# Zeros and copies in pieces, gathers without empty slots, and another order at the end of a routed feed-forward kernel

**Trace summary.** The page is one execution under the profiler, slowest core; times in us unless marked ns, Lnnn a source line. Parts: engine busy times, 40 slices in busy tenths (PEclk is TensorE's granted clock), DMA queues, the critical chain, the costliest instruction groups (busy, mean ns, idle before and its releaser), DMA issues.

```text
span 593.4 us, 7724 instructions
## 1 busy us (share of the span) xinstructions
PE 443.5 (75%) x2428; PEld 366.8 (62%) x2428; DVE 408.8 (69%) x735; ACT 351.9 (59%) x532; POOL 214.1 (36%) x178
## 2 busy tenths in 40 slices
PE   0030369378879898799868989899899999897870
PEld 0020256256558775677757878788787798795750
DVE  5960968999899997987865766666576667672010
ACT  5730547476657746654656877778587788783000
POOL 4000000000020000200234788888778788872440
PEclk9995679688888998899997999999899999999895
DMA  8498221031214130401859999999999999988686
GB/s 251 149 401 247 70 72 36 20 109 53 91 39 96 49 105 19 77 0 54 312 105 255 229 285 312 292 302 271 295 251 300 300 307 318 269 168 259 139 162 133
DMA packets 39035, 106.85 MB, mean 180 GB/s; under 512 B 5089, under 2 KB 5217, under 8 KB 38177
## 3 DMA queue, kind: packets, MB, share of 16 engines
q0 software_dynamic: 17200, 42.21, 34.3%
q1 hardware_dynamic: 19216, 60.04, 28.8%
q10 hardware_dynamic: 2592, 4.28, 1.9%
HBM read 72.70 MB, written 38.01 MB: 187 GB/s over the span
## 4 chain that ended last, share of the span: by engine, by line
PE 31%; DVE 24%; DMA 21%; issue 9%; ACT 5%; SPq 4%; POOL 3%; ACTq 0%; DVEq 0%; POOLq 0%
DMA flat_or_gathered<-token_rows,t_gather 12%; PE bank L366 9%; PE bank L367 9%; PE bank L368 9%; DMA work<-kT 4%; DVE work L890 4%; DMA out_rows<-y,t_scatter 4%; PE bank L490 3%; DVE work L887 2%; DVE work L911 2%; SPq L333 2%; DVE h_lo L935 2%; DMA half_sum<-y,t_scatter 2%; DVE work L903 2%; DVE work L839 2%
## 5 line engine op out<-in xcount | busy, mean ns | idle before, releaser
L1173 POOL DMA_DIRECT2D token_rows<-r_weight x4 | 3.4, 838 | 274.9 <-DVE r_weight L1040 274.9
L1239 POOL DMA_INDIRECT flat_or_gathered<-token_rows,t_gather x64 | 67.6, 1057 | 27.6 <-issue 17.4
L1125 DVE TENSOR_TENSOR parts<-work,parts 128x1024 fp32r<-128x1024 f32 x32 | 39.2, 1225 | 52.2 <-ACT parts L725 52.2
L1253 POOL DMA_INDIRECT out_rows<-y,t_scatter x34 | 63.3, 1862 | 26.6 <-ACT y L764 11.5
L1253 POOL DMA_INDIRECT half_sum<-y,t_scatter x30 | 56.9, 1897 | 22.5 <-ACT y L764 12.2
L764 ACT ACTIVATE y<-bank,slot_weight 128x512 f32<-128x512 f32 x64 | 43.7, 688 | 32.6 <-PE bank L368 21.9
L366 PE MATMUL bank<-parts,shared_up 128*128 128x512 f32 x128 | 55.0, 430 | 6.9 <-ACT h_relu L650 4.5
L366 PE MATMUL bank<-parts,gate_hi 128*32 128x512 f32 x16 | 8.1, 504 | 68.7 <-DVE parts L926 68.7
L366 PE MATMUL bank<-shared_down,h_hi 128*128 128x512 f32 x96 | 41.4, 431 | 21.8 <-DVE h_lo L935 20.3
L367 PE MATMUL bank<-parts,shared_up 128*128 128x512 f32 x128 | 53.5, 418 | 0.0
L368 PE MATMUL bank<-parts,shared_up 128*128 128x512 f32 x128 | 52.8, 412 | 0.0
(11 more groups left out here) (191 smaller groups left out, 1334.5 us busy)
## 6 DMA issues: line engine op xcount, KB each, us to landing
work<-upT SPq DMA_DIRECT2D x32, 512.0 KB, 8.8
work<-downT SPq DMA_DIRECT2D x32, 512.0 KB, 7.1
half_sum<-h_square SPq DMA_DIRECT2D x9, 512.0 KB, 6.1
work<-kT SPq DMA_DIRECT2D x16, 256.0 KB, 3.0
work<-xT SPq DMA_DIRECT2D x16, 256.0 KB, 3.1
token_rows<-rows_out ACTq DMA_DIRECT2D x16, 256.0 KB, 2.0
work<-half_sum SPq DMA_DIRECT2D x4, 1024.0 KB, 10.4
out_rows<-y POOLq DMA_DIRECT2D x12, 256.0 KB, 6.2
```

What stands on the lines that cost most here:

```text
L1125: dve.tensor_tensor(parts[u % 2][:, 1, 0:UPW], raw[:, u, 0:UPW], parts[u % 2][:, 0, 0:UPW].bitcast(FP), ALU.subtract).then_inc(s_upl, 1)
L1239: pl.indirect_dma_start(xe[:, u, h, :], None, rows[:, :], bass.IndirectOffsetOnAxis(ap=tgat[:, e * NS + h:e * NS + h + 1], axis=0)).then_i ...
L1253: pl.indirect_dma_start(dst[:, :], bass.IndirectOffsetOnAxis(ap=tscat[:, e * NS + h:e * NS + h + 1], axis=0), yb[:, 2 * x + h, :], None, c ...
```

**Old kernel.**

- Median of 3 runs: 594.36 us (593.48 to 601.61)
- Profiled execution: its time, its span: 595.17 us, 593.4 us
- TensorE, busy: 443.5 us (75%)
- VectorE, busy: 408.8 us (69%)
- ScalarE, busy: 351.9 us (59%)
- GpSimd, busy: 214.1 us (36%)
- Gathers (L1239), issue on GpSimd: 64 of 1057 ns, 67.6 us
- Scatters (L1253), issue on GpSimd: 34 of 1862 ns into `out`, 30 of 1897 ns into `half_sum`
- DMA queue of GpSimd: 17200 packets, 42.21 MB
- DMA queue of SyncE: 19216 packets, 60.04 MB
- Granted TensorE clock, mean: 0.913
- Zero stores (L333), issue to landing: 9 of 512 KB, median 6.1 us
- Chain that ended last: TensorE 31%, VectorE 24%, DMA 21%, issue 9%

**Computes.**

```python
# cond: r = x, k = v = side
decay = exp(-exp(w)) * (0.5 + 0.5 * tf)
ek, ekv = exp(min(k, 30)), exp(min(k, 30)) * v
nf, df = forward scans of ekv, ek;  nb, db = backward scans
euk = exp(min(u + k, 30))
flat = sigmoid(r) * (nf + nb - ekv + euk * v) / max(df + db - ek + euk, 1e-8) * (0.8 + 0.2 * tf)

# ffn: E = 32 experts in 8 groups, K = 4, CAP = 256 slots per expert
scores = sigmoid(flat @ gate_w.T)
topk_idx, topk_w = route_tokens(scores, bias_corr)       # 4 of 8 groups, then 4 experts
pos = place of each (row, choice) in its expert's list
valid = pos < CAP                                        # the rest is dropped
xe = zeros(E, CAP, D).at[e_flat, pos].set(flat[tok], mode='drop')
ye = relu(xe @ up_w.T) ** 2 @ down_w.T
routed = sum over the 4 choices of ye[e, pos] * weight   # 0 where not valid
shared = relu(flat @ shared_up.T) ** 2 @ shared_down.T
out = x + routed + shared
```

**Change tried.** Four things are changed.

1. SyncE no longer issues the zeros and the copies of x in one block. Turns with n = 3 to 6 each carry one 1 MB copy of x into `out`, turns with n = 7 to 16 each carry one 512 KB zero store. The zeros come from `xt_odd`, which ScalarE fills from GpSimd's zeroed `h_square`, so `h_square` need not wait for the stores.
2. In the index table of the gathers an empty slot holds a number beyond the last row (it was row 0), and the gather has a limit on the index and drops such slots.
3. `half_sum` is loaded and added into `out` in rows of 2 KB for all batches; the first three were in rows of 8 KB.
4. The down products of the last batch run token tile by token tile in the order 2, 3, 0, 1, with the 8 blocks of the hidden axis inside; they ran block by block with the four tiles inside. Only tiles 0 and 1 wait for the last expert's results.

```diff
@@ sync
-                    if s == 0 and c == 0:
-                        sp.wait_ge(s_zero, 1)
-                        sp.dma_start(out[NTOK:NTOK + CAP, :].rearrange("(h p) c -> p h c", h=NS),
-                                     hq[:, :, :]).then_inc(s_zst, 16)
-                        for q in range(NZ):
-                            sp.dma_start(half_sum[q * CAP:(q + 1) * CAP, :].rearrange("(h p) c -> p h c", h=NS),
-                                         hq[:, :, :]).then_inc(s_zst, 16)
-                        for b in range(B):
-                            sp.dma_start(out[b * T:(b + 1) * T, :].rearrange("(p j) c -> p (j c)", p=P),
-                                         xrow[b * T:(b + 1) * T, :].rearrange("(p j) c -> p (j c)", p=P)).then_inc(s_base, 16)
+                    if n < NC - 1 + B:
+                        b = n - NC + 1
+                        sp.dma_start(out[b * T:(b + 1) * T, :].rearrange("(p j) c -> p (j c)", p=P),
+                                     xrow[b * T:(b + 1) * T, :].rearrange("(p j) c -> p (j c)", p=P)).then_inc(s_base, 16)
+                    elif n < NC + B + NZ:
+                        q = n - NC - B
+                        if q < 0:
+                            sp.wait_ge(s_zero, 1)
+                            dst = out[NTOK:NTOK + CAP, :]
+                        else:
+                            dst = half_sum[q * CAP:(q + 1) * CAP, :]
+                        sp.dma_start(dst.rearrange("(h p) c -> p h c", h=NS), zeros).then_inc(s_zst, 16)
...
-                order = "(i p) c -> p i c" if b == B - 1 else "(p i) c -> p i c"
-                sp.dma_start(half_of(b), half_sum[b * T:(b + 1) * T, :].rearrange(order, p=P)).then_inc(s_half[b], 16)
+                sp.dma_start(half_of(b), half_sum[b * T:(b + 1) * T, :].rearrange("(i p) c -> p i c", p=P)).then_inc(s_half[b], 16)
@@ tensor
+            def last_down(i):
+
+                pe.wait_ge(s_hl, NJ * B)
+                pe.wait_ge(s_accf, NI * (B - 2) + i + 1)
+                if i < NS:
+                    pe.wait_ge(s_y, 2 * (E - 1) + i + 1)
+                for j in range(NJ):
+                    ins = three(acc[i][:, :], [last_h(x, j)[:, i, :] for x in (0, 1)], [w[:, j, :] for w in sdn], j == 0, j == NJ - 1)
+                ins.then_inc(s_acc, 1)
...
-            for j in range(NJ):
-                down(B - 1, j)
+            for i in LAST:
+                last_down(i)
@@ scalar
-                if J == 0:
-                    act.wait_ge(s_zst, 16 * (1 + NZ))
+                    act.wait_ge(s_zero, 1)
...
+                    if isinstance(e, int) and e == 1:
+                        act.wait_ge(s_zst, 16 * (1 + NZ))
...
+            act.wait_ge(s_zq, 1)
+            act.activation(xt_odd[:, :, :].rearrange("p c s -> p (c s)"), hq[:, :, :].rearrange("p h t -> p (h t)"),
+                           ACT.Copy).then_inc(s_zero, 1)
@@ vector
-                link(dve.tensor_scalar(tgat[:, :], tval, 1.0, 0.0, ALU.subtract, ALU.max))
+                after(link(dve.scalar_tensor_tensor(out=tgat[:, :], in0=tzero, scalar=float(2 * NTOK), in1=tval,
+                                                    op0=ALU.mult, op1=ALU.add)))
+                after(link(dve.tensor_scalar(tgat[:, :], tgat[:, :], 1, None, ALU.subtract)))
...
-            for i in range(NI):
-                dve.wait_ge(s_acc, NI * (B - 1) + i + 1)
+            for x, i in enumerate(LAST):
+                dve.wait_ge(s_acc, NI * (B - 1) + x + 1)
@@ gpsimd
+            seq(pl.memset(pool[:, 2 * NC * T:], 0.0))
...
                     pl.indirect_dma_start(xe[:, u, h, :], None, rows[:, :],
-                                          bass.IndirectOffsetOnAxis(ap=tgat[:, e * NS + h:e * NS + h + 1], axis=0)).then_inc(s_xg[u], 16)
+                                          bass.IndirectOffsetOnAxis(ap=tgat[:, e * NS + h:e * NS + h + 1], axis=0),
+                                          bounds_check=NTOK - 1, oob_is_err=False).then_inc(s_xg[u], 16)
...
-                pl.dma_start(out[b * T:(b + 1) * T, :].rearrange("(p i) c -> p i c", p=P), half_of(b), accum_op=ALU.add,
-                             max_dma_last_dim=8192).then_inc(s_whole, 16)
-            for i in range(NI):
-                pl.wait_ge(s_last, i + 1)
+                pl.dma_start(out[b * T:(b + 1) * T, :].rearrange("(i p) c -> p i c", p=P), half_of(b),
+                             accum_op=ALU.add).then_inc(s_whole, 16)
+            for x, i in enumerate(LAST):
+                pl.wait_ge(s_last, x + 1)
```

More of the change, by code:

```diff
@@ L190, in adaln_moe_kernel @@
         s_added = [sem(f"s_shared_added{n}") for n in range(NI)]
-        s_zero, s_zst = sem("s_zero"), sem("s_zero_stored")
+        s_zq, s_zero, s_zst = sem("s_zero_made"), sem("s_zero"), sem("s_zero_stored")
         s_raw = [sem(f"s_raw{n}") for n in range(RAW)]
@@ L208, in adaln_moe_kernel @@
         NCH = 8
+        LAST = (2, 3, 0, 1)
         PER = RAW
@@ L263, in half_of @@
             return raw[:, b, :].rearrange("p (i c) -> p i c", i=NI)
+        zeros = xt_odd[:, :, :].rearrange("p c s -> p (c s)").bitcast(FP).rearrange("p (h c) -> p h c", h=NS)
         def logits(b):
@@ L433, in down @@
                         pe.wait_ge(s_accf, NI * (b - 1) + i + 1)
[L434 to L440, removed]
+                    ins = three(acc[i][:, :], [h[:, J % 3, i * P:(i + 1) * P] for h in (hh, hl)],
                                 [w[:, j, :] for w in sdn], j == 0, j == NJ - 1)
@@ L1214, in _ @@
             seq(pl.tensor_tensor(low[:, :], low8[:, 0, :], low8[:, 1, :], ALU.add))
+            seq(pl.memset(pool[:, 2 * NC * T:], 0.0))
             pl.sem_inc(s_cst, 1)
-            pl.memset(hq[:, :, :], 0.0).then_inc(s_zero, 1)
+            pl.memset(hq[:, :, :], 0.0).then_inc(s_zq, 1)
             def add_shared(b):
```

**Forecast.** VectorE's chain paces the token stage, full DMA engines with GpSimd close behind the expert loop, the additions into the output the end. 594.4 - 19 + 1 - 9 - 1.5 = 566 us, 8 times in 10 between 554 and 577.

**Effect.** Change in run time: -3.8%.

The kernel after takes 573.67 us (570.4 to 575.65); the kernel before, run beside it, 594.78 us. The ratio is 0.962, 95% interval 0.953 to 0.970. The forecast was 566 us with a range of 554 to 577.

What follows compares the result with a forecast made beforehand.

Steps and rivals of the forecast that it cites:

- the main cause: Token stage: nine zero stores and four copies queued on SyncE ahead of the key tile stop VectorE for 19.81 us.
- the expert loop: Expert loop: gathering only filled slots cuts DMA traffic, giving back 9 of TensorE's 22 us wait for gathers.
- the end: After the loop: 4 MB of additions set the end; 2 KB rows let scatters through sooner, 1.5 us taken.
- The start: Token stage: zeros and copies issued one piece a turn take 19 us off the path, 1 us given back.
- the zero copy on ScalarE: Token stage: ScalarE makes the zero copy among its first exponentials, costing 1 us.
- the room that GpSimd left: Expert loop: GpSimd's scatters, gathers and gaps make 7.0 of the 7.5 us per expert, limiting the gain.
- the way to slower that the prediction named: Expert loop: limit test makes gathers cost 1.86 us for 1.06; kernel ends near 609 us; slower overall 0.03.

**Why the prediction held within its range, and where two of its terms were wrong.**

The forecast of 566 us was 7.7 us too low, inside its range of 554 to 577. It had the main cause right and the time at which the token stage ends; it promised too much for the expert loop and for the end.

**The main cause is the block of zero stores and copies ahead of a tile's load in SyncE's DMA queue.** Before, ten 512 KB zero stores (the prediction counted nine) and four 1 MB copies of x were issued in one block, and the key tile that VectorE needed next stood behind them. SyncE's queue in the trace of the kernel before:

```profile
26.36 0.33 SPq L304 DMA_DIRECT2D work<-xT  x1
26.73 0.43 SPq L330 DMA_DIRECT2D out_rows<-h_square  x1
27.21 11.14 SPq L333 DMA_DIRECT2D half_sum<-h_square  x9
38.39 4.16 SPq L336 DMA_DIRECT2D out_rows<-xrow  x4
42.59 0.58 SPq L301 DMA_DIRECT2D work<-kT  x1
```

The tile was issued at 42.59 us and landed 16.1 us later, where the median of the sixteen key tiles is 3.0 us; VectorE stood still for 19.81 us. With one piece a turn the tile is issued when its buffer is free:

```profile
32.25 0.33 SPq L304 DMA_DIRECT2D work<-kT  x1
37.55 0.33 SPq L307 DMA_DIRECT2D work<-xT  x1
37.92 0.52 SPq L333 DMA_DIRECT2D out_rows<-xrow  x1
```

That is the kernel after. So the block delayed the tile twice: SyncE, held up by issuing the block (11.14 us for nine stores, 4.16 for four copies; a single store takes 0.43 us to issue in the kernel after), came to it 10.3 us later, and it then landed behind all of the block. The third tile is done 20.1 us earlier and the table of slots 17.8 us earlier. With this part alone in the kernel before the time fell by 18.8 us (interval 13 to 24), out of 22.8 by the measured ratio of the whole change. The Trainium skill, "DMA: Bandwidth & Descriptors", section "Queues, rings and completion order", says that each engine consumes the descriptors of a queue in ring order. By that rule a load is taken up only after everything issued ahead of it, and the trace agrees with its 16.1 us.

One thing stays open. From 27 to 59 us the DMA engines worked at 320 GB/s, 96% of their time on this one queue. The runs don't separate the order within the queue from engines that were full: whether the tile would have come sooner through another queue was not tried.

**The start: right in size, the split partly luck.** I had forecast 19 us less and 1 us given back for the zero copy on ScalarE, 18 in sum; the table came 17.8 us earlier. The split was not that one. The copy cost nothing: the first tile was done at 25.42 us against 25.64. The 2.3 us between 20.1 and 17.8 were lost later. At the seventh tile the kernel after was 20.5 us ahead, at the eighth 18.2, at the ninth to twelfth 19.4, and from the thirteenth on 18.2 again. The first loss lies near 115 us, where VectorE waits for ScalarE's parts of the shared expert:

```profile
115.48 0.69 DVE L948 TENSOR_TENSOR h_lo<-h_square,h_hi 128x512 fp32r<-128x512 f32 x1 [1.60 <-ACT h_hi L674]
...
118.86 0.69 DVE L948 TENSOR_TENSOR h_lo<-h_square,h_hi 128x512 fp32r<-128x512 f32 x1 [0.52 <-ACT h_hi L674]
```

What lengthened these waits wasn't tried; that it came near to the 1 us set down for the copy is luck.

**The expert loop: the term that was mis-sized.** Gathering only the filled slots was to give back 9 of the 22 us that TensorE waits for gathers. The loop became 3.0 us shorter, and with the dropped slots alone in the kernel before the time fell by 3.8 us (interval 1 to 6). The empty slots were not too few: the gathers moved 12.69 MB less (42.21 to 29.52 MB in GpSimd's queue), at 2176 bytes a row 5832 of 8192 slots or 71%, where I had expected a quarter to a half.

The step that failed was the room that GpSimd left. I divided 240 us by 32 experts and got 7.5 us per expert against 7.0 of GpSimd's work, so 0.5 us of room. But the 240 us began before the first result was there. From the scatter of expert 0 to that of expert 29 it is 208.25 us, 7.18 per expert. Busy times of that stretch (length; PE, PEld, DVE, ACT, POOL; granted clock, DMA share, GB/s), before and after:

```profile
328.30:536.55 208.25, 193.59 (x1278) 172.44 (x1277) 139.19 (x204) 158.69 (x233) 167.09 (x112) 0.99 1.02 278
309.73:514.93 205.20, 193.51 (x1278) 174.88 (x1277) 138.65 (x204) 158.74 (x233) 168.78 (x112) 0.98 0.96 231
```

Before, GpSimd was busy for 167.09 us in 112 instructions, and 0.30 us pass between two of them: 200.7 us together. That leaves 7.6 us in all, 0.26 per expert; a saving of traffic could give more only if GpSimd's own work became shorter, and it didn't (168.78 us after). The kernel after took 3.0 of them and had 2.8 left (168.78 and 33.6 us in 205.20); with the dropped slots alone in the kernel before, the loop took 202.59 us, with 1.7 left. Dropping slots spares GpSimd nothing in sum: a gather takes 1.18 us now, before 1.06, and a scatter 1.78 instead of 1.88.

Two changes to the kernel after, one run each, show that GpSimd sets the pace there. With the gathers replaced by plain loads of fixed rows from SyncE's queue (the results are then wrong), the loop fell from 205.2 to 188.4 us though the DMA engines moved more, 304 GB/s against 231, and TensorE was busy for the whole of it. With a fill on GpSimd that made its work 1.53 us longer per expert, the loop rose by 1.40 us per expert. That GpSimd also set the pace of the kernel before rests on the count of its work alone, 200.7 of 208.25 us. TensorE's wait for gathers that had not landed was therefore a wait for their late issue, not only for their bytes. The Trainium skill, "DMA: Bandwidth & Descriptors", section "SWDGE vs HWDGE vs iDMA", says that for the DMAs of GpSimd a core of that engine computes each descriptor in software, one pair per operation. The trace agrees as far as it goes: a gather with most of its rows dropped held GpSimd for 1.18 us, one with all rows 1.06. So the way to slower that the prediction named, a gather as dear as a scatter, did not come; its sum gives 610 us and not 609.

**The end: mechanism half right, gain missing.** I had said that the additions into the output set the end and that TensorE's earlier down products are hidden behind them. So it was: the last product starts at 544.48 us instead of running to 574.6, and from the first addition to the end it is 27.3 us, before 27.4. In the first 22 us of the additions the DMA engines were full in both, a share of 0.98 before and 1.09 after, at 189 and 190 GB/s. I had also taken 1.5 us, since 2 KB rows would let the scatters beside them through sooner. They may have for one of two: ScalarE's wait for expert 29's scatter fell from 7.3 to 4.7 us, but GpSimd's wait for expert 30's rose from 4.5 to 6.9, while the loads of `half_sum` took a median of 13.4 us to land instead of 10.4. With the new order alone, in rows of 8 KB, the two waits were 8.4 and 4.1 us, so the rows and not the order moved them, as far as one run shows. With both parts of the end alone in the kernel before the ratio was 0.997 (0.993 to 1.001), and with the order alone the kernel took 593.49 us, in one run.

The errors add up: 9 and 1.5 us of forecast gain gave 3 and nothing, 7.5 us of the 7.7 between 566 and 573.67.

**What to carry to other kernels.**

Bulk traffic that nobody waits for soon should be cut in pieces and issued behind the loads of each turn; issued in one block it stops whatever is issued behind it, here for 19.8 us, though the queue was nearly idle afterwards. Before counting on less DMA traffic, add up what the issuing engine does per round, by its rows and its gaps, and hold it against the round's length measured in the steady part, from one round's mark to the next, not against the stage divided by its rounds: here that made 0.5 us of room out of 0.26. A wait named after a DMA can be a wait for its issue.

**What the runs showed of the hardware.**

- A gather whose indices are beyond the limit moves no row, but its slots stay in the queue as packets: in the loop 12672 packets carried 30.25 MB before, and 12660 carried 19.77 MB after, while the packets under 512 B rose from 2640 to 5041. The DMA engines' busy share fell only from 1.02 to 0.96 while the rate fell from 277 to 231 GB/s.
- The 4.19 MB that are added into the output took 27.4 us from the first issue to the end with 384 rows of 8 KB and 512 of 2 KB, and 27.3 us with 2048 rows of 2 KB.
